# Second product of the experts as four 32-row matmuls, and copies dealt anew between two engines

**Profiler page.** How to read it: one execution, slowest core, us unless ns; L and a number is a source line. 1 busy time by engine, 2 the same in 40 slices (tenths; PEclk the granted TensorE clock), 3 DMA queues, 4 the chain that set the end, 5 groups by cost and what they waited for, 6 DMA issues and landing times. The chain is left out here.

```text
span 3462.7 us, 44285 instructions
## 1 busy us (share of the span) xinstructions
PE 3212.3 (93%) x15360; PEld 2397.9 (69%) x15360; DVE 3000.0 (87%) x5381; ACT 1649.5 (48%) x1846; POOL 175.6 (5%) x119
## 2 busy tenths in 40 slices
PE   2899999999999999999999999999999999579579
PEld 1677677777777777777777777777777777355355
DVE  7999999998988888888888888898888884578768
ACT  1444453455555555555555555555555554243352
POOL 1001100100000000000000000000000000000000
PEclk8999999999999999999999999999999999789789
DMA  2000000001100000011000000110000000424423
GB/s 74 13 12 24 24 24 17 19 25 52 37 24 24 24 24 24 24 52 36 24 24 24 24 24 24 51 37 24 24 24 24 24 13 12 143 99 135 130 79 109
DMA packets 116097, 141.23 MB, mean 41 GB/s; under 512 B 4400, under 2 KB 111280, under 8 KB 112944
## 3 DMA queue, kind: packets, MB, share of 16 engines
q1 hardware_dynamic: 116016, 140.14, 12.3%
HBM read 89.80 MB, written 50.33 MB: 40 GB/s over the span
## 5 line engine op out<-in xcount | busy, mean ns | idle before, releaser
L283 PE MATMUL pair<-wcv_w,kf 128*128 128x256 f32 x4096 | 905.1, 379 | 3.7 <-ACT kf L382 3.7
L283 PEld LDWEIGHTS pair<-wcv_w,kf 128*128 128x128 f32 x4096 | 773.2, 190 | 133.4 <-issue 34.1
L275 PE MATMUL pair<-xk_hi,wck_w_hi 128*128 128x512 f32 x1024 | 411.6, 402 | 5.3 <-DVE xk_lo L598 5.3
L275 PE MATMUL pair<-xk_hi,wck_w_lo 128*128 128x512 f32 x1024 | 399.5, 390 | 0.0
L275 PE MATMUL pair<-xk_lo,wck_w_hi 128*128 128x512 f32 x1024 | 399.4, 390 | 0.0
L283 PE MATMUL pair<-wo_w,rw 128*128 128x256 f32 x1024 | 261.8, 414 | 63.6 <-DVE rw L641 63.6
L371 ACT ACTIVATE h<-pair,par 128x512 f32<-128x512 f32 x256 | 185.6, 777 | 264.7 <-PE pair L293 259.3
L415 ACT ACTIVATE th<-pair 128x1024 f32<-128x1024 f32 x64 | 65.7, 1026 | 500.3 <-PE pair L266 500.3
L398 ACT ACTIVATE v_sb<-pair 128x1024 f32<-128x1024 f32 x64 | 65.6, 1025 | 473.2 <-PE pair L266 473.2
L283 PEld LDWEIGHTS pair<-wo_w,rw 128*128 128x128 f32 x1024 | 213.4, 210 | 105.5 <-issue 70.0
L382 ACT ACTIVATE kf<-kf 128x1024 f32<-128x1024 f32 x256 | 271.5, 1060 | 8.1
(11 more groups left out here) (106 smaller groups left out, 5115.5 us busy)
## 6 DMA issues: line engine op xcount, KB each, us to landing
x_mem<-x SPq DMA_DIRECT2D x64, 512.0 KB, 2.9
x<-x_mem SPq DMA_DIRECT2D x48, 512.0 KB, 3.9
xa<-x_mem SPq DMA_DIRECT2D x32, 512.0 KB, 3.9
ring<-w_in SPq DMA_DIRECT2D x16, 1024.0 KB, 4.8
x<-x_in SPq DMA_DIRECT2D x16, 512.0 KB, 3.9
inner<-x_in SPq DMA_DIRECT2D x16, 512.0 KB, 5.6
x_mem<-xa SPq DMA_DIRECT2D x16, 512.0 KB, 6.4
out<-xa SPq DMA_DIRECT2D x16, 512.0 KB, 3.0
```

The lines of the kernel that those rows point to most:

```text
L275: last = pe.matmul(pair[:, j, :], w[a][:, cb, m * P:(m + 1) * P], inp[b][:, cb, :], start=cb == 0 and a + b == 0, stop=cb == CB - 1 and (a ...
L283: last = pe.matmul(pair[:, t // 2, (t % 2) * C:(t % 2 + 1) * C], inp[:, b, t * P:(t + 1) * P], w[:, b, :], start=b == 0, stop=b == nb - 1)
```

**Old kernel.**

| What | Value |
|---|---|
| Time, median of 3 runs | 3467.31 us (3467.19 to 3469.79) |
| Profiled execution, its own time | 3464.62 us |
| Span of the profiled execution | 3462.7 us |
| TensorE, VectorE, ScalarE busy | 3212.3, 3000.0, 1649.5 us |

**Task.**

```python
x = x + rwkv(layernorm(x))                                   # 16 x 512 x 256
grouped = layernorm(x).reshape(b, s // 32, 32, 256)
logits = einsum('bntd,des->bntes', grouped, Wc) + bc + tie
perm = (logits == max(logits, axis=-3))                       # one token of each group per expert and set
permuted = einsum('bntd,bntes->bnesd', grouped, perm)         # gather
inner = relu(einsum('bnesd,esdf->bnesf', permuted, W1) + b1)  # first product, f = 32
result_permuted = einsum('bnesf,esdf->bnesd', inner, W2) + b2 # second product
x = x + einsum('bnesd,bntes->bntd', result_permuted, perm)    # way back
```

**Change tried.** The block-diagonal tile and its spreading copies go. The second product becomes four matmuls of 32 rows per expert and half of the channels, each on its own row group of TensorE, and each writes 128 columns of the bank of its set. The bias is laid out by channel and is added in the copy from PSUM to `res_t`, which is now made per set, expert and half (128x128). The way back's copies no longer add the bias; one bank is copied by ScalarE and one by VectorE. In the gather ScalarE copies three banks of four and VectorE one.

```diff
-        b2 = sb("b2", [P, C])
+        b2 = sb("b2", [P, CB, ES])
...
 # TensorE, second product
+                    if q < 2:
+                        pe.wait_ge(inn, E_ * c + E_ - 8 * (1 - q))
+                    else:
                         pe.wait_ge(res_act, C1 * c + q - 1)
                         pe.wait_ge(res_dve, C1 * c + q - 1)
                     for j in range(2):
                         e = 2 * q + j
-                        pe.wait_ge(spread_act, E_ * c + e + 1)
-                        pe.wait_ge(spread_dve, E_ * c + e + 1)
+                        pe.wait_ge(inn, E_ * c + e + 1)
                         for cb in range(CB):
-                            last = pe.matmul(banks[4 * (q % 2) + CB * j + cb][:],
-                                             w2[:, (e // OCT) % 2, e % OCT, cb * P:(cb + 1) * P],
-                                             spread[:, e % SPREAD].rearrange("p s n -> p (s n)"), start=True, stop=True)
+                            for s in range(S_):
+                                last = pe.matmul(banks[4 * (q % 2) + s][:, (CB * j + cb) * NG:(CB * j + cb + 1) * NG],
+                                                 w2[EF * s:EF * s + EF, (e // OCT) % 2, e % OCT, cb * P:(cb + 1) * P],
+                                                 inner[EF * s:EF * s + EF, e, :], start=True, stop=True,
+                                                 tile_position=(EF * s, 0))
...
 # TensorE, way back
-                        pe.wait_ge(rc, 2 * (TD * c + t - 1))
+                        pe.wait_ge(rc_act, TD * c + t - 1)
+                        pe.wait_ge(rc_dve, TD * c + t - 1)
...
 # ScalarE, gather
-                        for g in range(2):
+                        for g in range(GT - 1):
...
 # ScalarE, second product (spread_low and its calls are gone)
-                    for cb in range(CB):
-                        last = act.activation(res_t[:, :, cb, 2 * q * S_:(2 * q + 1) * S_].rearrange("p n s -> p s n"),
-                                              banks[4 * (q % 2) + cb][:].rearrange("p (s n) -> p s n", s=S_), ACT.Identity)
+                    for s in range(S_ // 2):
+                        for j in range(2):
+                            es = (2 * q + j) * S_ + s
+                            for cb in range(CB):
+                                last = act.activation(res_t[:, :, cb, es], banks[4 * (q % 2) + s][:, (CB * j + cb) * NG:(CB * j + cb + 1) * NG],
+                                                      ACT.Identity, bias=b2[:, cb, es:es + 1])
                     last.then_inc(res_act, 1)
+                for t in range(TD):
+                    act.wait_ge(rtd, TD * c + t + 1)
+                    if t >= 2:
+                        act.wait_ge(od, TD * c + t - 1)
+                    act.activation(res[:, t % 2, 0:2, :], banks[2 * (t % 2)][:].rearrange("p (g c) -> p g c", g=2),
+                                   ACT.Identity).then_inc(rc_act, 1)
...
 # VectorE, gather
-                        for g in range(2, GT):
+                        for g in range(GT - 1, GT):
...
 # VectorE, second product (spread_high and its calls are gone)
-                dve.memset(work[:], 0.0).then_inc(zeroed, 1)
...
-                    for cb in range(CB):
-                        last = dve.tensor_copy(res_t[:, :, cb, (2 * q + 1) * S_:(2 * q + 2) * S_].rearrange("p n s -> p s n"),
-                                               banks[4 * (q % 2) + CB + cb][:].rearrange("p (s n) -> p s n", s=S_))
+                    for s in range(S_ // 2, S_):
+                        for j in range(2):
+                            es = (2 * q + j) * S_ + s
+                            for cb in range(CB):
+                                last = dve.tensor_scalar(res_t[:, :, cb, es], banks[4 * (q % 2) + s][:, (CB * j + cb) * NG:(CB * j + cb + 1) * NG],
+                                                         b2[:, cb, es:es + 1], None, ALU.add)
                     last.then_inc(res_dve, 1)
...
 # VectorE, way back
-                    for a in range(2):
-                        dve.tensor_tensor(res[:, t % 2, 2 * a:2 * a + 2, :],
-                                          banks[2 * (t % 2) + a][:].rearrange("p (g c) -> p g c", g=2),
-                                          b2[:].unsqueeze(1).to_broadcast([P, 2, C]), ALU.add).then_inc(rc, 1)
+                    dve.tensor_copy(res[:, t % 2, 2:4, :], banks[2 * (t % 2) + 1][:].rearrange("p (g c) -> p g c", g=2))\
+                       .then_inc(rc_dve, 1)
```

More of the change, by code:

```diff
@@ L681, in experts @@
     ROWS = E_ * NG // (TT * C)
-    SPREAD = 2 * TT * C // (S_ * NG)
     ctx = ExitStack()
@@ L703, in experts @@
         pT = work[:, CB * T:CB * T + 2 * TT * ES].rearrange("p (b t es) -> p b t es", b=2, t=TT)
-        spread = work[:].rearrange("p (b s n) -> p b s n", b=SPREAD, s=S_)
         res = work[:].rearrange("p (b g c) -> p b g c", b=2, g=GT)
@@ L725, in experts @@
         w_loaded, w1d, inn = sem("w_loaded"), sem("w1d"), sem("inn")
-        zeroed, spread_act, spread_dve = sem("zeroed"), sem("spread_act"), sem("spread_dve")
         w2d, res_act, res_dve = sem("w2d"), sem("res_act"), sem("res_dve")
-        rtd, rc, od, fin = sem("rtd"), sem("rc"), sem("od"), sem("fin")
+        rtd, od, fin = sem("rtd"), sem("od"), sem("fin")
+        rc_act, rc_dve = sem("rc_act"), sem("rc_dve")
         xr_loaded, stored = sem("xr_loaded"), sem("stored")
@@ L898, in _ @@
                         pe.wait_ge(w_loaded, 16 * (2 * NOCT * c + NOCT + q // (OCT // 2)) + 16)
-                    if q >= 2:
+                    if q < 2:
+                        pe.wait_ge(inn, E_ * c + E_ - 8 * (1 - q))
+                    else:
                         pe.wait_ge(res_act, C1 * c + q - 1)
@@ L927, in _ @@
                         back(t + 1)
-                    pe.wait_ge(rc, 2 * (TD * c + t) + 2)
+                    pe.wait_ge(rc_act, TD * c + t + 1)
+                    pe.wait_ge(rc_dve, TD * c + t + 1)
                     if t >= 2:
@@ L970, in _ @@
                         perm_rows(s + 1)
[L971 to L981, removed]
                 for q in range(C1):
                     act.wait_ge(w2d, C1 * c + q + 1)
-                    for e in range(2 * q + SPREAD, min(2 * q + SPREAD + 2, E_)):
-                        spread_low(e)
-                    for cb in range(CB):
-                        last = act.activation(res_t[:, :, cb, 2 * q * S_:(2 * q + 1) * S_].rearrange("p n s -> p s n"),
-                                              banks[4 * (q % 2) + cb][:].rearrange("p (s n) -> p s n", s=S_), ACT.Identity)
-                    last.then_inc(res_act, 1)
+                    for s in range(S_ // 2):
[4 more added lines that the diff above has]
+                                                      ACT.Identity, bias=b2[:, cb, es:es + 1])
+                    last.then_inc(res_act, 1)
+                for t in range(TD):
[4 more added lines that the diff above has]
+                                   ACT.Identity).then_inc(rc_act, 1)
         @block.vector
@@ L1050, in _ @@
                                       b1[:, e:e + 1], 0.0, ALU.add, ALU.max).then_inc(inn, 1)
[L1051 to L1058, removed]
                 for q in range(C1):
                     dve.wait_ge(w2d, C1 * c + q + 1)
-                    for e in range(2 * q + SPREAD, min(2 * q + SPREAD + 2, E_)):
-                        spread_high(e)
-                    for cb in range(CB):
-                        last = dve.tensor_copy(res_t[:, :, cb, (2 * q + 1) * S_:(2 * q + 2) * S_].rearrange("p n s -> p s n"),
-                                               banks[4 * (q % 2) + CB + cb][:].rearrange("p (s n) -> p s n", s=S_))
+                    for s in range(S_ // 2, S_):
[4 more added lines that the diff above has]
+                                                         b2[:, cb, es:es + 1], None, ALU.add)
                     last.then_inc(res_dve, 1)
@@ L1125 @@
         "w2_in": a["L0_ffn_W2"].reshape(E_ // OCT, OCT, S_, C, EF).transpose(0, 2, 4, 1, 3).reshape(E_ // OCT, P, OCT * C),
-        "b2_in": a["L0_ffn_b2"].reshape(ES, C),
+        "b2_in": a["L0_ffn_b2"].reshape(ES, CB, P).transpose(2, 1, 0),
     }
```

**After the run.** Faster: a run takes 1.7% less time than it did.

| | Before | After |
|---|---|---|
| Median | 3467.86 us (3467.19 to 3469.79, 4 runs) | 3408.38 us (3406.23 to 3411.90, 4 runs) |
| Ratio | 1 | 0.9829, 95% interval 0.9812 to 0.9846 |
| Span of the profiled execution | 3462.7 us | 3405.0 us |

What follows compares the result with a forecast made beforehand. It took VectorE to bound the gather and way back, and TensorE the second product. Terms of -24, -16, -10 and +5 us summed to -45, or 3422 us; leaning careful, it predicted 3425, range 3400 to 3455.

Steps and rivals of the forecast that it cites:

- Second product: Expert phase, second product: TensorE bounds it at 3.6 us per pair; four 32-row matmuls make ScalarE's copies the limit; -16 us.
- Gather: Expert phase, gather: moving two of VectorE's four copies to ScalarE saves 1.5 us a step; -24 us, less at half clock.
- ScalarE's loop, the rival: Gather: ScalarE's copies and two gathers form a loop of about 9.5 us, almost VectorE's new step; no chance of its own.
- Way back: Expert phase, way back: with half the copying on ScalarE, TensorE becomes the limit; -0.16 us for 32 tiles twice, -10 us.
- The step that failed: Way back: VectorE fills its 1.59 us period and TensorE waits 0.17 us for it in each tile.
- Clock: Start of the way back: TensorE, having idled in the second product, enters at a lower clock; +5 us.
- The way in which the time would have ended on the other side: Expert phase: 0.5 us copies (+13), gather gain lost at half clock, way back's clock costing 10 more; 3488 us; slower 0.06.

**Why the prediction was right, and which terms were mis-sized.**

The direction and the main mechanism held, and 3408 us lies inside the range of 3400 to 3455. That the forecast sum of -45 us comes as near as it does to the measured one (-59.5 by the medians, -57.7 by the two profiles) is in part luck, since its terms erred in opposite ways: 25 us too little from the second product, 7 too much from the gather and nearly 8 too much from the way back with its clock.

**Second product: the mechanism right, the term too small (16 us forecast, 41 measured). This is the main cause of the whole gain.** The prediction said that TensorE bounds the stage at 3.6 us per pair of experts and that four 32-row matmuls side by side hand the bound to the copies. Both are shown. With nearly all spreading copies taken out of the kernel before, TensorE ran without a gap and the time fell only from 3465.7 to 3460.7 us. With the new second product alone, the gather's and the way back's copies dealt as before, it fell to 3425.2, 40.5 us. With half of the new copies left out the stage fell from 39.7 to 24.0 us per chunk. The prediction then priced a 128x128 copy at 0.39 us and a pair at 3.1. It does not say how it came there: a quarter of its long copy (0.96) is 0.24 us, its small spread of the same 128 columns took 0.32, and 0.39 lies above both. In a row the copies take 0.285 us each at full clock; with the slower pairs at half clock and the ends of the stage a pair takes 39.7 / 16 = 2.48 us: 20 of the 25 us missed. The other 5 are on the side of before: the stage took 60.2 / 16 = 3.76 us per pair with its ends and its hand-overs, not 3.6.

The Trainium skill, "TensorEngine Tiling (Array Packing)", section "PSUM Bottleneck", says that once tiling has sped TensorE up, the copy out of PSUM may become the bottleneck. The trace agrees: two engines busy 38 of 39.7 us, TensorE 27.

**Gather: right, and too large (24 us forecast, 17 by the borders of the stages).** VectorE was on the path of a step, as forecast, and still is: in the steady steps it rests only while it waits 1.1 us for GpSimd's power. ScalarE's loop, the rival, has 2 us to spare (its terms add up to 9.1 us, not to the 9.5 of the prediction). The prediction gave 1.5 us to each of sixteen steps, and less where the clock is at half. The steady steps gained more, from 11.7 to 9.7 us on average in the first chunk and from 11.9 to 9.7 in the second, but there are only five in each chunk: 21 us. At full clock a step gained 1.7 us (11.3 to 9.55). The rest comes from the steps at a lower clock, where the prediction expected less. In five of the ten steady steps before, TensorE's gather ran at half clock, VectorE waited 0.3 to 0.45 us for it, then started its two copies together with ScalarE's and took 2.5 us for them instead of 1.9, so the step took 12.2 to 12.4 us. After the change no steady step does that. The first steps kept their length, and the last ones, in which VectorE has nothing to normalise, became 1.4 to 2.4 us longer per chunk, because each round then waits for ScalarE's three copies in a row (3.0 us, against 2.0 to 2.5 for two). With the copies dealt two and two again and the rest as changed the kernel took 3424.2 us, 15.8 more.

**Way back: wrong (10 us forecast, 1.1 found).** The step that failed reads a gap of 0.17 us ahead of TensorE's weight load, put down to VectorE, as time that a faster copy would give back. VectorE was indeed busy all the time, and so were TensorE's matmuls; ten microseconds of the kernel before:

```profile
core 0: us, PE busy (x) PEld busy (x) DVE busy (x) ACT busy (x) POOL busy (x), PEclk, DMA share, GB/s
3425.00:3435.00 10.00, 10.00 (x103) 6.44 (x100) 10.00 (x20) 0.00 (x0) 0.00 (x0) 1.00 0.50 157
```

With the copies on two engines VectorE rests 0.5 us per tile, the gap is still 0.17 us and only its releaser has changed; a tile takes 1.59 us as before. It also took 1.59 us in both kernels in which VectorE alone copied after the new second product. Only the last tile, which has no next tile's transposes beside it, is 0.55 us shorter in each chunk (0.90 us from the tile ahead of it, instead of 1.45).

**Clock: right in kind, 5 us forecast, about 2.4 measured at the start of the way back.** The prediction said that a TensorE that idles in the second product enters the way back at a lower clock. In the kernel before the granted clock was 1.00 throughout the second product, TensorE working with hardly a pause. In the changed kernel TensorE waits for copies between its bursts and the clock averages 0.68, moving between 2.4 and 1.2 GHz. The first sixteen transposes of the way back, in the first and the second chunk of the kernel before and in the second chunk after:

```profile
3155.08 3.10 PE L920 MATMUL bank<-ident,big 128*128 128x128 f32 x16 [2.05 <-ACT big L987]
...
3406.14 1.94 PE L920 MATMUL bank<-ident,big 128*128 128x128 f32 x16 [2.05 <-ACT big L987]
...
3347.34 3.65 PE L922 MATMUL bank<-ident,big 128*128 128x128 f32 x16 [2.66 <-ACT big L981]
```

In the second chunk they take 3.65 us instead of 1.94, and TensorE is 1.8 us later at the products of the second tile. In the first chunk the kernel before paid most of this already, since its clock fell to half 0.6 us into the way back (3.10 us); the change costs 0.6 us more. The last tiles give 1.1 us of these 2.4 back. The two way backs together became 2.6 us longer, because 1.4 us more lie between the first chunk's last matmul and the next gather, where VectorE's idle time grows from 4.30 to 5.76 us; what caused that was not tried. With half of the copies left out the clock was 1.00 in the second product and at the start of the way back.

The way in which the time would have ended on the other side (small copies at 0.5 us, no gain in the gather, a slow clock in the way back) did not come about: in the trace one small copy does last about 0.5 us, 545 ns on ScalarE, but they overlap and one ends every 0.30 on average. By its own terms, +13 and +10 on 3467, that way would have ended at 3490 us, not at the 3488 of the prediction.

**What to carry to other kernels.**

When a faster TensorE hands the bound to the copies, price a row of copies by the distance from one to the next, not by the duration of one, and expect the copies' count and layout to be the next thing to work on. Before paying a wait of TensorE to a faster partner, see if TensorE's own work fills the period: two engines can each be busy all the time, and then relieving one gains nothing. A split of copies that suits the steady steps can be the wrong one for the last steps, where one of the engines has nothing else to do. When two engines copy into the same tile, look at whether they start together and how near their columns lie.

**What the runs showed of the hardware.**

ScalarE and VectorE slow each other down when they copy in step, each writing close to where the other writes in the same rows. The gather of the kernel before shows it best: there the columns of the two engines lie 8 bytes apart, and each engine makes two copies of 128x512 per round. In 12 of the 32 rounds of the two chunks both started within 0.02 us of each other, and VectorE's two copies took 2.43 to 2.50 us; in the other 20 they started at least 0.39 us apart, and the same copies took 1.86 to 1.98 us. One round of each kind:

```profile
3312.32 1.98 ACT L966 ACTIVATE big<-bank 128x512 f32<-128x512 f32 x2 [1.48 <-PE bank L857]
3312.86 1.96 DVE L1039 COPY big<-bank 128x512 f32<-128x512 f32 x2
...
3316.33 2.44 ACT L966 ACTIVATE big<-bank 128x512 f32<-128x512 f32 x2 [1.60 <-PE bank L857]
3316.33 2.44 DVE L1039 COPY big<-bank 128x512 f32<-128x512 f32 x2 [1.51 <-PE bank L857]
```

In the second product of the changed kernel, reversing the order in which VectorE takes the two experts of a pair, with the same work and the same waits, brought a copy of 128x128 from 0.285 to 0.253 us, start to start, and the stage from 39.7 to 36.3 us per chunk. With long copies there, 128x512 took 1.14 us each at full clock where the two engines wrote neighbouring sets of one expert, and 0.96 in the kernel before, where they wrote different experts and also started 0.3 us apart. Reversing the order, or a later start, also changes which columns of PSUM the two read at one moment, so whether the collision lies in SBUF or in PSUM was not tried and stays open.

The Trainium skill, "SBUF — State Buffer", section "Door 1: The DMA port swizzle", states that SBUF has lines of 16 bytes and that each access that goes on to a new line pays a penalty. The trace agrees for one engine: two of ScalarE's copies of 128x512 with a step of 1 KB between elements take 1.92 us in a row, 0.96 each, and one into contiguous columns takes 0.60.

Matmuls of 32 rows side by side paid less than fourfold: the four 512-column matmuls of a pair took 3.45 us in the kernel before without spreading, and the sixteen of 128 columns take 1.17 us at the same clock, 2.9 times less.
